# Attention A: score matmuls as 64-row tiles, causal masks off TensorE

## The diff under test

The stacks of side 1 use rows 0 to 63 and those of side 2 rows 64 to 127, and a score matmul names 64 rows instead of 128. The mask matmuls are gone. For units on the diagonal, VectorE adds a block of masks (zeros, then the triangle) in the same instruction that takes the maximum, writing the sum back to PSUM. For the transposed side GpSimd overwrites the masked part of the exponentials' diagonal block with zeros, and the product waits for it. The clearing of the stacks of side 2 moves from GpSimd to VectorE, ahead of the first load.

```diff
--- before.py
+++ after.py
@@ -36,6 +36,7 @@
 A_D = 4
 A_ROWS = A_D * len(A_TERMS)
 A_K = A_ROWS + 3
+SIDE2, HALF_ROWS = 64, 64
 LAG = 3
 RING1, RING2 = 3, 3
 TURN_OUT_AT, TURN_MAX_AT = 2, 6
@@ -296,6 +297,8 @@
             units1 = [(i, c, min(c + BANK, (i + 1) * P)) for i in range(NT) for c in range(0, (i + 1) * P, BANK)]
             units2 = [(i, max(i * P, c), c + BANK) for i in range(NT) for c in range(0, T, BANK) if c + BANK > i * P]
             n1, n2 = len(units1), len(units2)
+            first_unit = {i: n for n, (i, _, _) in reversed(list(enumerate(units2)))}
+            last_unit = {i: n for n, (i, _, _) in enumerate(units2)}
             pt_bufs = 4
             with ExitStack() as ctx:
                 def sem(name):
@@ -307,8 +310,7 @@
                 k2 = [sb(f"aa_k2_{i}", [P, T], BF16, ctx=ctx) for i in range(2)]
                 pt = [sb(f"aa_pt{i}", [P, T], ctx=ctx) for i in range(pt_bufs)]
                 vst = [sb(f"aa_vst{i}", [P, NT, 32], ctx=ctx) for i in range(2)]
-                masks = sb("aa_masks", [P, 2, P], ctx=ctx)
-                maskb = sb("aa_maskb", [P, 2, P], BF16, ctx=ctx)
+                upper = sb("aa_upper", [P, BANK], ctx=ctx)
                 identb = sb("aa_identb", [P, P], BF16, ctx=ctx)
                 pmax = sb("aa_pmax", [P, CH, NT], ctx=ctx)
                 negmax = sb("aa_negmax", [P, NT], ctx=ctx)
@@ -326,7 +328,7 @@
                 psM = psT[:, 0, :].bitcast(BF16)[:, 0:P]
                 u_view = psT[:].rearrange("p m (j e) -> p m j e", j=CH)
                 masks_in, cleared, consts = sem("masks_in"), sem("cleared"), sem("consts")
-                cleared2 = sem("cleared2")
+                causal = sem("causal")
                 in1, in2 = [sem("in1_0"), sem("in1_1")], [sem("in2_0"), sem("in2_1")]
                 ready1, taken1 = sem("ready1"), sem("taken1")
                 ready2, exped = sem("ready2"), sem("exped")
@@ -353,31 +355,29 @@
                 with nc.Block() as block:
                     @block.sync
                     def _(sp):
-                        sp.dma_start(masks[:], io["masks"].rearrange("m p n -> p m n")).then_inc(masks_in, 16)
-
                         sp.wait_ge(cleared, 1)
-
-                        def load(head, q, k, done):
+                        sp.dma_start(upper[:, BANK - P:], io["masks"][0]).then_inc(masks_in, 16)
+
+                        def load(head, q, k, row, done):
                             for side, dst in (("q", q), ("k", k)):
                                 src = parts_a[side][ds(head, 1)].rearrange("a e r t -> (a e r) t")
-                                sp.dma_start(dst[0:A_ROWS, :], src).then_inc(done, 16)
+                                sp.dma_start(dst[row:row + A_ROWS, :], src).then_inc(done, 16)
 
                         def load_max(head, par):
 
                             sp.wait_ge(m_row, head + 1)
-                            sp.dma_start(q2[par][A_ROWS:A_K, :].rearrange("a (t n) -> a t n", n=P), mrow[:]).then_inc(m_in, 16)
+                            sp.dma_start(q2[par][SIDE2 + A_ROWS:SIDE2 + A_K, :].rearrange("a (t n) -> a t n", n=P), mrow[:]).then_inc(m_in, 16)
 
                         for g in range(2):
-                            load(g, q1[g], k1[g], in1[g])
-
-                        sp.wait_ge(cleared2, 2)
+                            load(g, q1[g], k1[g], 0, in1[g])
+
                         for g in range(2):
-                            load(g, q2[g], k2[g], in2[g])
+                            load(g, q2[g], k2[g], SIDE2, in2[g])
                         load_max(0, 0)
                         for g in range(2):
 
                             sp.wait_ge(ready1, n1 * (g + 1))
-                            load(g + 2, q1[g], k1[g], in1[g])
+                            load(g + 2, q1[g], k1[g], 0, in1[g])
 
                         def step(s, par, half):
                             if has_head(s, 1):
@@ -385,11 +385,11 @@
                             if has_head(s, 4):
 
                                 sp.wait_ge(ready1, n1 * (s + 3))
-                                load(s + 4, q1[par], k1[par], in1[par])
+                                load(s + 4, q1[par], k1[par], 0, in1[par])
                             if has_head(s, 2):
 
                                 sp.wait_ge(ready2, n2 * (s + 1))
-                                load(s + 2, q2[par], k2[par], in2[par])
+                                load(s + 2, q2[par], k2[par], SIDE2, in2[par])
 
                         for k in range(0, H // 2 - 2):
                             step(k * 2, 0, k)
@@ -401,7 +401,12 @@
                     def _(dve):
                         link = Linked(dve, clear_steps)
                         for stack in q1 + k1:
-                            nc.vector.memset(stack[:].bitcast(mybir.dt.uint32), 0)
+                            nc.vector.memset(stack[0:HALF_ROWS, :].bitcast(mybir.dt.uint32), 0)
+                        for stack in q2:
+                            nc.vector.memset(stack[SIDE2:SIDE2 + HALF_ROWS, :].bitcast(mybir.dt.uint32), 0)
+                        for stack in k2:
+                            nc.vector.memset(stack[SIDE2:SIDE2 + HALF_ROWS, :], 1.0)
+                        nc.vector.memset(upper[:], 0.0)
                         for v in vst:
                             link(nc.vector.memset(v[:], 0.0))
                             nc.vector.memset(v[:, :, HD], 1.0)
@@ -409,9 +414,9 @@
                         nc.vector.memset(zeros[:], 0.0)
                         nc.vector.memset(rsum[:], 0.0).then_inc(cleared, 1)
 
+                        nc.vector.tensor_copy(identb[:], identf[:]).then_inc(consts, 1)
+
                         dve.wait_ge(masks_in, 16)
-                        nc.vector.tensor_copy(maskb[:], masks[:])
-                        nc.vector.tensor_copy(identb[:], identf[:]).then_inc(consts, 1)
 
                         def normalise(head):
 
@@ -427,8 +432,13 @@
                             for n, (i, c0, c1) in enumerate(units1):
 
                                 dve.wait_ge(ready1, head * n1 + (n + 1))
-                                nc.vector.tensor_reduce(pmax[:, c0 // BANK, i:i + 1], ps1[(head * n1 + n) % RING1][:, 0:c1 - c0], AX,
-                                                        ALU.max).then_inc(taken1, 1)
+                                scores, most = ps1[(head * n1 + n) % RING1][:, 0:c1 - c0], pmax[:, c0 // BANK, i:i + 1]
+                                if c1 == (i + 1) * P:
+                                    step = nc.vector.tensor_tensor_reduce(scores, scores, upper[:, BANK - (c1 - c0):],
+                                                                          1.0, 2 * MASKED, ALU.add, ALU.max, most)
+                                else:
+                                    step = nc.vector.tensor_reduce(most, scores, AX, ALU.max)
+                                step.then_inc(taken1, 1)
                                 if n == NORMALISE_AT and before is not None:
                                     normalise(before)
 
@@ -455,14 +465,15 @@
 
                     @block.gpsimd
                     def _(pool):
-                        for stack in q2 + k2:
-                            last = nc.gpsimd.memset(stack[:].bitcast(mybir.dt.uint32), 0)
-                        last.then_inc(cleared2, 1)
-
-                        pool.wait_ge(cleared2, 1)
-                        for stack in k2:
-                            last = nc.gpsimd.memset(stack[0:A_K, :], 1.0)
-                        last.then_inc(cleared2, 1)
+                        nothing = nc.gpsimd.to_reg(0.0)
+
+                        def mask_diagonal(head, i):
+                            unit = head * n2 + first_unit[i]
+
+                            pool.wait_ge(exped, unit + 1)
+                            block = pt[i % pt_bufs][:, i * P:(i + 1) * P]
+                            nc.gpsimd.affine_select(block, block, [[1, P]], ALU.is_ge, nothing, base=0,
+                                                    channel_multiplier=-1).then_inc(causal, 1)
 
                         pool.wait_ge(cleared, 1)
 
@@ -495,6 +506,8 @@
 
                                     nc.gpsimd.tensor_tensor(word[:], zeros[:, 0:1], zeros[:, 0:1], ALU.add)
                                 copy_values(s + 1, 1 - par)
+                            for i in range(NT):
+                                mask_diagonal(s, i)
                             if has_head(s, 2):
                                 split_max(s + 2)
 
@@ -540,14 +553,6 @@
                     def _(pe):
 
                         pe.wait_ge(consts, 1)
-                        last_unit = {i: n for n, (i, _, _) in enumerate(units2)}
-
-                        def masked(out, lhsT, rhs, mask):
-                            if mask is None:
-                                return nc.tensor.matmul(out, lhsT, rhs, start=True, stop=True)
-                            nc.tensor.matmul(out, lhsT, rhs, start=True, stop=False)
```

(14 more changed lines are left out.)

## The computation

```
x = x + attn_a(layernorm(x))      # where the change acts
x = x + ffn(layernorm(x))
x = x + attn_b(layernorm(x))
x = x + ffn(layernorm(x))

# attn_a: B, T, C, H = 2, 2048, 256, 16; q3, k3 have 3 numbers a head, v has 16
scores = q3 @ k3^T * scale + (q3 . dir)[:, None] * (k3 . dir)[None, :]
scores = where(tril, scores, -inf)
out    = softmax(scores) @ v      # then @ wo
```

## The kernel as it stood

| what | value |
|---|---|
| time, median of 2 runs | 3076.71 us (3066.32 to 3087.09) |
| profiled execution: its time, its slowest core's span | 3082.88 us, 3081.1 us |
| spans of the 8 cores | 3050.9 to 3081.1 us |
| granted TensorE clock over the span | 0.870 to 0.882 |
| PE busy over the span | 2271.8 us (74%) |
| DVE busy | 2532.6 us (82%) |
| ACT busy | 2370.4 us (77%) |
| POOL busy | 844.3 us (27%) |
| TENSOR_REDUCE of the maxima (L430), 640 | 357.0 us busy |
| ACTIVATE of the exponentials (L533), 640 | 305.8 us busy |

### Profiler output for the unedited kernel

How to read it: one execution, slowest core, us unless ns; L and a number is a source line. 1 busy time by engine, 2 the same in 40 slices (tenths; PEclk the granted TensorE clock), 3 DMA queues, 4 the chain that set the end, 5 groups by cost and what they waited for, 6 DMA issues and landing times. The chain is left out here.

```text
span 3081.1 us, 29989 instructions; the slowest of 8 cores (3050.9 to 3081.1 us)
## 1 busy us (share of the span) xinstructions
PE 2271.8 (74%) x10980; PEld 865.3 (28%) x10980; DVE 2532.6 (82%) x3249; ACT 2370.4 (77%) x2101; POOL 844.3 (27%) x274
## 2 busy tenths in 40 slices
PE   5599999889663676866767768667686676776856
PEld 3133333254340122222222222222222222222213
DVE  3777787255575999999999999999999999999943
ACT  1166666710024989999999999999999999999991
POOL 0100000000010062542624426336254262442600
PEclk8799999977785788988988889888898898888987
DMA  2100000000021000000000000000000000000001
GB/s 65 28 12 17 17 12 14 7 29 0 16 62 41 11 0 11 3 8 11 1 11 11 1 11 0 11 11 1 11 3 9 10 1 11 11 1 1 1 0 40
DMA packets 28242, 39.77 MB, mean 13 GB/s; under 512 B 5824, under 2 KB 23104, under 8 KB 28096
## 3 DMA queue, kind: packets, MB, share of 16 engines
q1 hardware_dynamic: 28096, 37.86, 4.4%
HBM read 27.68 MB, written 9.96 MB: 12 GB/s over the span
## 5 line engine op out<-in xcount | busy, mean ns | idle before, releaser
L1422 POOL TENSOR_TENSOR ab_f<-ab_f 128x3072 f32<-128x3072 f32 (+2 forms) x150 | 794.7, 5307 | 1182.5 <-DVE ab_neg L1346 1182.5
L1275 PE MATMUL ab_psX<-ab_f,ab_per_right 128*128 128x512 f32 x768 | 432.4, 646 | 300.6 <-ACT ab_f L1452 300.4
L1340 DVE TENSOR_SCALAR ab_f<-ab_psC 128x1024 f32<-128x1024 f32 (+1 forms) x614 | 597.6, 1033 | 49.0 <-PE ab_psC L1246 24.7
L1356 DVE TENSOR_TENSOR ab_f<-ab_psC,ab_f 128x1024 f32<-128x1024 f32 (+1 forms) x615 | 591.2, 1033 | 5.9 <-PE ab_psC L1250 4.2
L1246 PE MATMUL ab_psC<-ab_qs,ab_ks 97*128 97x512 bf16 (+1 forms) x1024 | 392.8, 421 | 167.4 <-DVE ab_f L1340 94.4
L1461 ACT ACTIVATE ab_f<-ab_f 128x2048 f32<-128x2048 f32 x256 | 492.0, 1922 | 1.0
L1246 PE MATMUL ab_psC<-X 97*128 97x512 bf16 (+1 forms) x1024 | 382.1, 408 | 118.8 <-DVE ab_f L1340 85.1
L1438 ACT ACTIVATE ab_f<-ab_f 128x4096 f32<-128x4096 f32 x128 | 454.8, 3608 | 3.2 <-POOL ab_f L1422 2.3
L1470 ACT ACTIVATE ab_f<-ab_f 128x4096 f32<-128x4096 f32 x128 | 450.9, 3603 | 1.7 <-DVE ab_f L1356 1.5
L430 DVE TENSOR_REDUCE aa_pmax<-aa_ps 128x1 f32<-128x512 f32 (+3 forms) x640 | 357.0, 605 | 92.7 <-PE aa_ps L550 56.8
L533 ACT ACTIVATE aa_pt<-aa_ps 128x512 f32<-128x512 f32 (+3 forms) x640 | 305.8, 548 | 147.3 <-PE aa_ps L550 142.6
(11 more groups left out here) (187 smaller groups left out, 2118.7 us busy)
## 6 DMA issues: line engine op xcount, KB each, us to landing
f_ew<-in_expert_w SPq DMA_DIRECT2D x4, 1024.0 KB
aa_q<-parts_a_q SPq DMA_DIRECT2D x32, 96.0 KB
aa_k<-parts_a_k SPq DMA_DIRECT2D x32, 96.0 KB
parts_b_q<-pb_part SPq DMA_DIRECT2D x24, 128.0 KB
parts_b_k<-pb_part SPq DMA_DIRECT2D x24, 128.0 KB
X<-in_x SPq DMA_DIRECT2D x4, 512.0 KB, 8.5
parts_a_q<-pa_part SPq DMA_DIRECT2D x24, 64.0 KB, 1.9
parts_a_k<-pa_part SPq DMA_DIRECT2D x24, 64.0 KB, 1.9
```

Source lines behind the costliest of these rows:

```text
L1275: nc.tensor.matmul(psX[k % 2][:], per_right[:], f[:, i, c:c + BANK], start=True, stop=False)
L1340: last = nc.vector.tensor_scalar(place_of(n)[:, a:b, :], cosine, CLIP, -CLIP, ALU.min, ALU.max)
L1356: last = nc.vector.tensor_tensor(place_of(n)[:, a:b, :], numerator, place_of(n)[:, a:b, :], ALU.mult)
L1422: nc.gpsimd.tensor_tensor(cols, cols, cols, ALU.mult).then_inc(squared, 1)
```

## Expected

TensorE was taken to bound attention A, with VectorE the limit afterwards; 63 us won over 14 heads, less about 5 us of clearing and a few us of clock, net about 55 us: 3022 us, range 2990 to 3070.

## Timing with the edit

The kernel now needs 1.5% less time.

The changed kernel takes 3031.84 us (median of 11 runs, 3028.79 to 3059.21) where the kernel before took 3088.42 us on the same chip (median of 10). The ratio is 0.985, 95% interval 0.9812 to 0.9889: faster by 1.5%, about 46 us, with 34 to 58 us inside the interval. Timed once more it came to 0.9872 (0.9794 to 0.995). The two medians are a little further apart than the ratio says, for runs in which one half of the chip was disturbed are left out of it.

What follows compares the result with a forecast made beforehand.

Steps and rivals of the forecast that it cites:

- TensorE sets the pace before: Attention A, 160 to 560 us: TensorE busy 394.2 of 400 us, 29.6 of a 30.0 us head, at full clock.
- The masks off TensorE give 1.9 us a head: Attention A: removing 32 mask matmuls a head, about 0.06 us each, saves TensorE 1.9 us.
- The halves take a whole side away, 7.4 us a head: Attention A: if both sides run side by side, TensorE needs about 20.3 us a head and VectorE limits at 23.7.
- 25.5 us a head: Attention A: estimated head time, 4.5 us less, times 14 heads with maxima beside them: 63 us.
- The clock may fall, a few us, with TensorE idle more often: Attention A: TensorE idle more often may lower the clock, giving back a few us more.
- The masks join 16 of VectorE's maxima at 0.5 us: Attention A: 16 of VectorE's 40 maxima a head also add the mask; 0.5 us allowed.
- The longer clearing ahead of the first load costs 5 us: Start of attention A: VectorE also clears the stacks that GpSimd cleared, giving back about 5 us.
- GpSimd's mask holds the last product: End of a head in attention A: the last product waits for GpSimd's mask too; no separate size given.
- Nothing for the last two heads: End of attention A: the 63 us gain counted only 14 heads with maxima beside them; no term for others.
- The strongest way to the other side: Attention A: halves do not overlap, tile switches drain, masks delay; more than the mask matmuls' 27 us lost: 3095 us.

## Afterwards

### Why the prediction was right in its sum and not in its steps

The forecast was 3022 us, 55 us less than 3077; measured were 3031.8 us and a gain of 46 us (34 to 58). The time, its direction and its range held. The steps behind it did not, and that the sum came out so near is in part luck: two misses cancelled.

The main cause of the measured gain is that the two sides' score matmuls run side by side in the two halves of the array. With them put back on 128 rows and the masks left off TensorE, a head took 28.85 us, against 25.3 us at full clock with the halves and 29.95 us before. That kernel took 3052.4 us beside 3059.8 us for the kernel before; in the same timing the halves, with only GpSimd's masks left out, took 3029.3 us. So the halves gave about 23 us and the rest of the change about 7. With 64 rows but both sides in the same half, where nothing can overlap, the kernel took 3310 us. The steps, one by one:

- **TensorE sets the pace before.** Right: it was busy 29.5 us of each 29.95 us head, at clock 1.00.
- **The masks off TensorE give 1.9 us a head.** Mis-sized: 1.1 us, from the kernel with score matmuls on 128 rows and no mask matmuls. The stretch ahead of a head's first product, 8.4 us, is held by VectorE and ScalarE, and there nothing is won.
- **The halves take a whole side away, 7.4 us a head, so TensorE needs 20.3 us and VectorE becomes the limit at 23.7.** This step failed. The halves gave 3.5 us a head and TensorE is still busy 23.8 of 25.3 us. The forecast took the greatest of each engine's sum over a head; but the head has two parts, and their limits add. One head of the kernel before, split at its first product (busy us of PE, PEld, DVE, ACT and POOL, then clock, DMA share, GB/s):

```profile
293.10:301.55 8.45, 8.00 (x52) 4.12 (x51) 8.14 (x19) 7.80 (x17) 1.62 (x7) 1.00 0.16 48
301.55:323.05 21.50, 21.50 (x185) 7.48 (x184) 15.55 (x27) 11.87 (x26) 0.00 (x0) 1.00 0.01 2
```

Before its first product (8.45 us before, 8.05 us after) the head runs at VectorE's and ScalarE's pace, and TensorE's saving is worth 0.4 us. Behind it (21.50 to 17.10 us) TensorE is busy all the time. By the starts of the matmuls, 10.4 us of this are the products and the switches to and from them, in both kernels. The scores and masks there took 11.1 us before, 10.0 without the mask matmuls on 128 rows, and 6.7 with the halves: two thirds and not half of 10.0, so even here the overlap is not complete. With VectorE's work cut from 23 to 14.5 us, they took 6.2 us and a head fell by only 1.1 us.
- **25.5 us a head.** At full clock it was 25.3 us. That is luck: the forecast came from VectorE's 23.7 us, 0.5 for the masks and an allowance for the products at the head's end, not from the two parts.
- **The clock may fall, a few us, with TensorE idle more often.** It fell, but the size was wrong and idle time is not shown to be the cause. On core 3 the 13 heads between 168.5 and 512.7 us took 26.5 us on average at clock 0.81 to 1.00, 1.2 us above 25.3: some 15 us. On core 4 of a second trace, whose clock stood only at 0.50 or 1.00 here, it was 26.1 us, some 10 us. With score matmuls on 128 rows the clock was 1.00 in each of these heads on every core. With 64 rows one after the other it was 0.50 while TensorE was busy without a break, so how much of the array is filled counts. In the changed kernel the falls are short and come in the stretch ahead of the first product. One head of core 1 (its first product starts at 297.55 us), ahead of, in and behind such a fall:

```profile
288.56:293.80 5.24, 4.11 (x25) 1.46 (x24) 5.07 (x19) 4.83 (x11) 2.23 (x10) 1.00 0.24 77
293.80:297.20 3.40, 3.40 (x16) 1.15 (x12) 2.73 (x8) 2.35 (x6) 0.51 (x2) 0.50 0.00 0
297.20:304.39 7.19, 7.19 (x56) 1.87 (x57) 6.92 (x18) 5.23 (x11) 0.88 (x3) 1.00 0.00 0
```

In that stretch TensorE runs score matmuls on 64 rows and a few transposes, no products, and is also idle more than before (busy 6.59 of 8.05 us, against 8.00 of 8.45, and 7.74 of 8.39 on 128 rows). Which of the two brings the fall there is open. And not all of core 3's 15 us belong to the change: its first head stood at 0.81, as the first head did on core 0 of the kernel before, which took 34.4 us:

```profile
162.90:197.30 34.40, 33.84 (x231) 12.71 (x234) 23.96 (x46) 20.13 (x42) 1.63 (x7) 0.81 0.04 12
```

- **The masks join 16 of VectorE's maxima at 0.5 us.** Not even that: 23.3 to 23.6 us a head after, 23.7 before.
- **The longer clearing ahead of the first load costs 5 us.** 6.2 us in time; with the clearing put back on GpSimd alone the kernel took 3019.4 us instead of 3025.5. The whole later start was 8.4 us on core 7; the other 2 us are open.
- **GpSimd's mask holds the last product.** It did not: without it a head at full clock took the same 25.3 us.
- **Nothing for the last two heads, which have no maxima beside them.** The forecast had no term for them, but with the halves their scores have nothing to overlap with. On core 7 the stretch that holds the end of the last head with maxima and the start of the first without took 28.2 us instead of 26.8, and what follows 37.6 us instead of 34.0, at clock 0.86 instead of 1.00: 5 us lost.

On core 7 this adds up: 42.0 us won in 13 whole heads (389.3 to 347.3) and 1.2 us in the piece ahead of them, 8.4 us lost at the start and 5.0 at the end, 29.8 us in all. Over the cores attention A is 28 to 30 us shorter, not 55.

What is left of the 46 us is not shown to be the change's. In the profiles it arose in the first feed-forward, which no step had: some cores ran it in 184 us at clock 0.80, others in 159 us at 0.93, and the slowest core makes the time. Such cores appeared in traces of the kernel before (6 and 7) and of the changed kernel (2 and 3). When both were timed once more, their lowest times were 3057.3 and 3024.3 us, 33 us apart. Whether the change makes such cores rarer is open; the interval of that second timing (0.9794 to 0.995) holds both 33 and 46 us.

So two misses cancelled in the forecast time. The gain of attention A was 25 us too high, and the 3077 us that it was taken from were about 19 us above the kernel's lowest times in the two later timings (3057.9 and 3057.3 us).

The strongest way to the other side, 3095 us, needed halves that do not overlap. With both sides' rows in the same half this was seen, and it was much slower than that: 3310 us, since the clock fell with the overlap gone.

### What to carry to other kernels

Cut a repeated step where the binding engine changes before you sum: a saving on one engine counts only in the part that this engine holds, and the parts' limits add. Small tiles paid on TensorE here only while they ran side by side; check the granted clock beside the busy time, for half-filled matmuls one at a time cost more than they saved (50.9 us a head, against 28.85 on all rows). Look also at the parts of the stage that have no partner to overlap with. Work moved to another engine ahead of a stage's first load was paid in full: 6.2 us for 6.4 us of clearing.

### What the runs showed of the hardware that was not expected

- TensorE busy 50.91 of 50.91 us with score matmuls on 64 rows at a time was granted clock 0.50 (1.2 GHz); the same instructions on 128 rows were granted 1.00 (2.4 GHz). In later heads of the first kernel the clock was 0.53 to 0.72, with TensorE busy 38.1 of 38.6 us at 0.72.
- Two matmuls on different halves, of 64 rows and 512 columns each, started 0.01 us apart and took 0.39 us each, beside 0.38 us for one on 128 rows.
- With both halves in use the clock fell to 0.50 (1.2 GHz) for a part of the stretch of a head in which TensorE waited for VectorE and ScalarE between pairs, and was 1.00 again where the products ran.
- Matmuls on 128 rows do not bring the full clock by themselves: in the first heads' maxima, where TensorE waits for VectorE between matmuls, the clock from 100 to 140 us was 0.54 to 0.59 by core on 128 rows without mask matmuls, and 0.68 to 0.88 in the kernel before, where a mask matmul follows each one on the diagonal.
- VectorE's add-and-maximum over 128x512 in PSUM took 0.705 us and its accumulator read 0.142 us, beside 0.686 us for the plain maximum, yet VectorE's busy time a head did not grow.
